# The edge-counting stage of a graph layer: six slots per group fixed, weight transform pieces between the counts, counts finished two tiles later, element passes moved off GpSimd

## The edit

Six chunks per group are unrolled in place of four, and a pass of the loop takes two more in place of four. A transform of one tile is cut into eight pieces, six of them set between the unrolled counts and two after the loop. Turning the next tile comes right after the loop. VectorE's split of a tile's counts is done in the tile after next, and the degree products are taken along inside the tiles. Splitting the layer's weights and bias goes from GpSimd (three passes a piece) to one pass of ScalarE and one of VectorE, and the normalisation of the rows from GpSimd to ScalarE.

```diff
...
@@ -34,10 +34,13 @@
 NW = N // WD
 SRC_LOW = 256
 SRC_HIGH = 5
-SLOTS = 4
-PASS = VB * SLOTS
+LEAD = 6
+STEP = 2
+FIXED = VB * LEAD
+ROUND = VB * STEP
 RING = 10
 SUM_BANKS = (VB + 1) // 2
+TRANSFORM_LOW = (2, 8, 14, 20, 24)
...
-            def split_transform(k):
-                pool.wait_ge(wg_in[k % 2], 16 * (k // 2 + 1))
-                split(wg_hi[:, k, :], wg_lo[:, k, :], w_stage[:, k % 2, :], pool_chain, SPLIT * k)
-                if k + 2 < KD:
-                    pool.wait_ge(pool_chain, SPLIT * (k + 1))
-                    pool.dma_start(w_stage[:, k % 2, :], wg[:, k + 2, :]).then_inc(wg_in[k % 2], 16)
...
-            early = {0: range(0, 4), 1: range(4, KD)}
-            for b in range(NT):
-                for k in early.get(b, ()):
-                    split_transform(k)
-                if b == 2:
-                    pool.wait_ge(pool_chain, SPLIT * KD)
-                    pool.sem_inc(wg_split, 1)
-                    pool.dma_start(sel_stage, wsel).then_inc(sel_in, 16)
-                pool.wait_ge(rstd_ready, b + 1)
-                pool.tensor_scalar(xb[:, b % 2, :], xb[:, b % 2, :], mean2[:, b % 2:b % 2 + 1], rstd[:, b % 2:b % 2 + 1],
-                                   ALU.add, ALU.mult).then_inc(xn_ready, 1)
+            for k in range(2, KD):
+                pool.wait_ge(wg_split, k - 1)
+                pool.dma_start(w_stage[:, k % 2, :], wg[:, k, :]).then_inc(wg_in[k % 2], 16)
+            pool.wait_ge(wg_split, KD)
+            pool.dma_start(sel_stage, wsel).then_inc(sel_in, 16)
...
+            def low_of_transform(k):
+                dve.wait_ge(wg_high, k + 1)
+                dve.scalar_tensor_tensor(wg_lo[:, k, :], w_stage[:, k % 2, :], SW, wg_hi[:, k, :], ALU.mult, ALU.subtract)\
+                    .then_inc(wg_split, 1)
+
+            for k in range(2):
+                low_of_transform(k)
...
-            chain.step(dve.tensor_scalar(walk[:, 5:6], walk[:, 4:5], float(SLOTS), None, ALU.max))
+            chain.step(dve.tensor_scalar(walk[:, 5:6], walk[:, 4:5], float(STEP - LEAD), float(STEP), ALU.add, ALU.max))
             chain.step(dve.tensor_copy(walk_i[:, :], walk[:, 5:6]))
-            chain.step(dve.tensor_scalar(walk_i[:, :], walk_i[:, :], 2, None, ALU.logical_shift_right))
+            chain.step(dve.tensor_scalar(walk_i[:, :], walk_i[:, :], STEP.bit_length() - 1, None, ALU.logical_shift_right))
             dve.tensor_copy(walk[:, 6:7], walk_i[:, :]).then_inc(walk_ready, 1)
+            low_of_transform(2)
...
             def scale_of_tile(t):
+                par = t % 2
                 dve.wait_ge(std_ready, t + 1)
-                dve.reciprocal(rstd[:, t % 2:t % 2 + 1], std[:, t % 2:t % 2 + 1]).then_inc(rstd_ready, 1)
-
+                chain.step(dve.reciprocal(rstd[:, par:par + 1], std[:, par:par + 1]))
+                dve.tensor_tensor(offset2[:, par:par + 1], mean2[:, par:par + 1], rstd[:, par:par + 1], ALU.mult)\
+                    .then_inc(rstd_ready, 1)
+
+            def low_of_bias():
+                dve.wait_ge(bias_high, 2)
+                dve.scalar_tensor_tensor(bias_rows[32:33, :], bias_f32[32:33, :], SW, bias_rows[32:33, :], ALU.mult,
+                                         ALU.subtract).then_inc(bias_rows_ready, 1)
+
+            scale_of_tile(0)
             dve.wait_ge(plan_ready, 1)
             block_keys(0)
             following = rounds_of(dve, 0)
             firsts = firsts_of(dve, 0)
             for b in range(NT):
                 rounds, before = following
-                for v in range(VB):
-                    for s in range(SLOTS):
-                        number = SLOTS * v + s
-                        slot, again = number % RING, number // RING
-                        if b:
-                            dve.wait_ge(hot_used[slot], PASS // RING * before + PASS // RING * b + again)
-                        elif again:
-                            dve.wait_ge(hot_used[slot], again)
-                        one_hot(slot, firsts[v] + s, v, b % 2)
-                    if v == 0:
-                        scale_of_tile(b)
-                    if v == 3:
+                for number in range(FIXED):
+                    v, s = divmod(number, LEAD)
+                    slot, again = number % RING, number // RING
+                    if b:
+                        dve.wait_ge(hot_used[slot], ROUND // RING * before + FIXED // RING * b + again)
+                    elif again:
+                        dve.wait_ge(hot_used[slot], again)
+                    one_hot(slot, firsts[v] + s, v, b % 2)
+                    if number == 4:
                         low_of_turned(b, 0, 6)
-                if b >= 1:
-                    add_self(b - 1)
-                with dve.Fori(0, rounds) as i:
-                    for v in range(VB):
-                        for s in range(SLOTS):
-                            number = SLOTS * v + s
-                            slot, again = number % RING, number // RING
-                            column = nc.s_assert_within(
-                                firsts[v] + SLOTS * (i + 1) + s, 0, ECOLS - 1,
-                                skip_runtime_bounds_check_because="the plan keeps every first chunk that far from the end")
-                            dve.wait_ge(hot_used[slot], PASS // RING * before + PASS // RING * i + PASS // RING * (b + 1) + again)
-                            one_hot(slot, column, v, b % 2)
+                    if number == 12 and b >= 2:
+                        a_low(b - 2)
+                    if number == 16 and b + 1 < NT:
+                        scale_of_tile(b + 1)
+                    if b == 0 and number in TRANSFORM_LOW:
+                        low_of_transform(3 + TRANSFORM_LOW.index(number))
+                    if b == 0 and number == 26:
+                        low_of_bias()
                 if b + 1 < NT:
                     block_keys(b + 1)
                     following = rounds_of(dve, b + 1)
+                with dve.Fori(0, rounds) as i:
+                    for number in range(ROUND):
+                        v, s = divmod(number, STEP)
+                        slot = number % RING
+                        column = nc.s_assert_within(
+                            firsts[v] + STEP * i + (LEAD + s), 0, ECOLS - 1,
+                            skip_runtime_bounds_check_because="the plan keeps every first chunk that far from the end")
+                        dve.wait_ge(hot_used[slot], ROUND // RING * before + ROUND // RING * i + FIXED // RING * (b + 1))
+                        one_hot(slot, column, v, b % 2)
+                if b + 1 < NT:
                     firsts = firsts_of(dve, b + 1)
                 if b >= 1:
-                    a_low(b - 1)
+                    add_self(b - 1)
+            a_low(NT - 2)
...
+            def high_of_transform(k):
+                act.wait_ge(wg_in[k % 2], 16 * (k // 2 + 1))
+                act.activation(wg_hi[:, k, :], w_stage[:, k % 2, :], ACT.Copy, scale=SW).then_inc(wg_high, 1)
+
+            def normalise_tile(t):
+                par = t % 2
+                act.wait_ge(rstd_ready, t + 1)
+                act.activation(xb[:, par, :], xb[:, par, :], ACT.Identity, bias=offset2[:, par:par + 1],
+                               scale=rstd[:, par:par + 1]).then_inc(xn_ready, 1)
+
+            for k in range(2):
+                high_of_transform(k)
             act.wait_ge(const_in, 32)
             tile_statistics(0)
+            high_of_transform(2)
+            normalise_tile(0)
+            high_of_transform(3)
+            high_of_transform(4)
+            tile_statistics(1)
+            high_of_turned(0, 0, 6)
+            for k in range(5, KD):
+                high_of_transform(k)
+            act.wait_ge(bias_step, 2)
+            act.wait_ge(bias_in, 32)
+            for row in (0, 32):
+                act.activation(bias_rows[row:row + 1, :], bias_f32[row:row + 1, :], ACT.Copy, scale=SW).then_inc(bias_high, 1)
             for b in range(NT):
+                if b >= 1 and b + 1 < NT:
+                    tile_statistics(b + 1)
                 if b + 1 < NT:
-                    tile_statistics(b + 1)
-                high_of_turned(b, 0, 6)
+                    normalise_tile(b + 1)
+                for part in range(SUM_BANKS):
+                    take_sums(b, part)
+                if b + 1 < NT:
+                    high_of_turned(b + 1, 0, 6)
...
+            def degrees(b):
+                pe.wait_ge(a_lo_ready, b + 1)
+                for t in range(NT):
+                    pe.matmul(ps[:, 5, t:t + 1], aT_hi[:, b, t, :], ones16[:, 0:1], start=(b == 0 and t == 0), stop=False,
+                              skip_group_check=True)
+                    last = pe.matmul(ps[:, 5, t:t + 1], aT_lo[:, b, t, :], ones16[:, 0:1], start=False,
+                                     stop=(b == NT - 1), skip_group_check=True)
+                if b == NT - 1:
```

(72 more changed lines are left out.)

## The computation

```python
edge_index = jnp.stack([src, dst])                       # 40000 edges, sorted by dst, 1250 nodes
x = x + _L0_gnn_ref(_layernorm(x), edge_index, W, b)
# _L0_gnn_ref: with one self loop per node added to the edges
h = jnp.einsum('nd,od->no', x, W) + b                    # 1250 x 1024 by 1024 x 1024
deg = jnp.zeros((num_nodes,)).at[row].add(1.0)
norm = deg[row] ** -0.5 * deg[col] ** -0.5
out = jax.ops.segment_sum(norm[:, None] * h[col], row, num_segments=num_nodes)
...
x = x + _L0_ffn_ref(_layernorm(x)[None], ...)[0]         # attention with gated experts, then an MLP
```

## The kernel as it stood

| quantity | value |
|---|---|
| time, median of 3 (lowest to highest) | 3087.05 us (3083.89 to 3087.12) |
| profiled execution, time | 3082.53 us |
| profiled execution, span | 3080.7 us |
| PE / DVE / ACT / POOL busy, whole span | 93% / 65% / 43% / 15% |
| first one-hot of the first tile starts | 30.64 us |
| stretch 240 to 260 us: PE, DVE, ACT busy, granted clock | 14.84, 10.33, 4.35 us, 0.88 |
| stretch 260 to 280 us: PE, DVE, ACT busy, granted clock | 18.64, 14.88, 2.69 us, 0.78 |
| first degree product starts | 362.44 us |
| first scaling of `dis` after the degrees (DVE, chain) | 368.51 us |

### One profiled run, no edit

One profiled execution on the slowest core, in us unless ns is written; L12 is line 12 of the kernel. 1 busy time (PEld: TensorE's weight loads), 2 busy tenths in 40 slices (PEclk: granted clock), 3 DMA queues, 4 the chain that ended last, 5 costly groups with the idle time before them and its releaser, 6 DMA issues.

```text
span 3080.7 us, 53806 instructions
## 1 busy us (share of the span) xinstructions
PE 2866.2 (93%) x20209; PEld 1617.2 (52%) x20209; DVE 2001.9 (65%) x4490; ACT 1313.1 (43%) x2591; POOL 476.8 (15%) x334
## 2 busy tenths in 40 slices
PE   2878797799999999999999999999999999999988
PEld 1333354455555555555555556565655555555544
DVE  7656567475748575757666666757575757575875
ACT  1121244262626353535344444535353626262463
POOL 6000101220202020111111111111010202020430
PEclk9877799899999999999999999999999999999999
DMA  3211122521203030202020212121111212020344
GB/s 99 76 55 57 48 67 73 122 71 26 76 21 87 16 89 15 82 19 78 23 74 26 71 30 67 42 55 46 51 54 43 62 35 69 28 75 21 101 93 116
DMA packets 94387, 181.66 MB, mean 59 GB/s; under 512 B 8450, under 2 KB 56118, under 8 KB 94012
## 3 DMA queue, kind: packets, MB, share of 16 engines
q1 hardware_dynamic: 46170, 120.87, 13.1%
q10 hardware_dynamic: 43794, 41.93, 5.6%
q0 software_dynamic: 4176, 15.49, 2.4%
HBM read 160.98 MB, written 22.40 MB: 60 GB/s over the span
## 4 chain that ended last, share of the span: by engine, by line
PE 77%; DVE 15%; ACT 3%; issue 3%; DVEq 1%; DMA 1%; POOL 0%; SPq 0%; ACTq 0%; POOLq 0%
PE ps L1767 24%; PE ps L1734 24%; PE ps L1752 7%; PE ps L1598 4%; PE ps L1831 4%; PE ps L1796 2%; PE ps L1815 2%; PE ps L1816 2%; DVE pT L1145 2%; PE ps L1908 2%; DVE mx L1138 1%; PE ps L1886 1%; DVE h_lo L919 1%; DVE og L1171 1%; DVE vt L1128 1%
## 5 line engine op out<-in xcount | busy, mean ns | idle before, releaser
L1767 PE MATMUL ps<-wqkv_hi,xT_hi 128*128 128x512 f16 x1280 | 486.1, 380 | 3.2 <-DVE v L1117 3.2
L1734 PE MATMUL ps<-wo_hi,og_hi 128*128 128x512 f16 x1280 | 485.2, 379 | 2.9 <-DVE arena L1220 1.5
L1767 PE MATMUL ps<-wqkv_lo,xT_hi 128*128 128x512 f16 x1280 | 485.8, 379 | 0.0
L1767 PE MATMUL ps<-wqkv_hi,xT_lo 128*128 128x512 f16 x1280 | 485.6, 379 | 0.0
L1734 PE MATMUL ps<-wo_hi,og_lo 128*128 128x512 f16 x1280 | 485.0, 379 | 0.0
L1734 PE MATMUL ps<-wo_lo,og_hi 128*128 128x512 f16 x1280 | 484.9, 379 | 0.0
L1440 ACT ACTIVATE p<-ps,consts 125x500 f32<-125x500 f32 x400 | 269.2, 673 | 257.6 <-PE ps L1816 159.4
L769 POOL TENSOR_TENSOR wo_lo<-stage,wo_hi 128x1024 f16<-128x1024 f32 x64 | 150.7, 2355 | 1335.5 <-ACT stage L1475 1335.5
L1145 DVE TENSOR_TENSOR pT<-p,pT 125x500 f16<-125x500 f32 x400 | 299.0, 763 | 78.4 <-ACT pT L1442 78.4
L1151 DVE SCALAR_TENSOR_TENSOR arena<-ps,arena 125x512 f32<-125x512 f32 x312 | 214.3, 687 | 98.1 <-PE ps L1734 96.6
L1442 ACT ACTIVATE pT<-ps,consts 125x500 f16<-125x500 f32 x400 | 270.3, 676 | 0.0
(11 more groups left out here) (274 smaller groups left out, 5030.8 us busy)
## 6 DMA issues: line engine op xcount, KB each, us to landing
stage<-wqkv SPq DMA_DIRECT2D x128, 320.0 KB, 2.9
go_b<-goT_dram ACTq DMA_DIRECT2D x160, 250.0 KB, 4.2
stage<-wo SPq DMA_DIRECT2D x64, 512.0 KB, 3.9
xb<-x SPq DMA_DIRECT2D x20, 448.0 KB
a_dram<-h_hi SPq DMA_DIRECT2D x10, 560.0 KB
h_lo<-a_dram SPq DMA_DIRECT2D x10, 560.0 KB
x_dram<-xb SPq DMA_DIRECT2D x10, 500.0 KB
x_dram<-rowvecs POOLq DMA_DIRECT2D x10, 500.0 KB, 21.1
```

The costliest lines, as they stand in the source:

```text
L1734: last = pe.matmul(ps[:, 6 + half, :], o_part_[:, j % 2, k, a, :], w_part[:, k, half * HALF:(half + 1) * HALF], start=(k == 0 and o_part_ ...
L1767: last = pe.matmul(ps[:, values_bank(i), :], x_part[:, k, i, :], w_part[:, k, 2 * P:WQKV], start=(k == 0 and x_part is xT_hi and w_part is ...
```

## Forecast, written ahead of the run

The prediction took VectorE and TensorE taking turns in the counting stage as the bound, with a tile going from 30.6 to 26 us. Savings of 41 + 10 + 4 = 55 us gave 3032 us, range 3008 to 3062.

## Measured

New time over old: 0.9668, so faster.

The changed kernel takes 2983.5 us (2982.67 to 2984.56, 4 runs) against 3086.64 us (3083.89 to 3087.12, 4 runs): ratio 0.9668, 95% interval 0.9653 to 0.9683. That is 103 us less, where 55 us were forecast. Nearly all of the difference lies in the counting stage. Its marks in the two traces are the five closing products of a tile's counts (the 125x1 matmuls, L1633 before, L1671 after) and the reciprocal behind the degrees.

The account below looks back on a forecast made before the run.

Parts of the forecast that it names:

- the period of a tile: Counting stage: a tile falls from 30.6 us to 26 us, so nine tiles save about 41 us.
- The 3 us: Counting stage: allowance between VectorE's some 23 us and the 26 us period, as part of the work stays at half clock.
- The 23 us: VectorE's need per tile: 14.4 us of chunks, about 3.7 us of other passes, about 5 us for seven register loads.
- The old period of 30.6 us: Counting stage before: the same four-matmul step at 98.71 us and, eight tiles later, at 343.46 us.
- both engines take turns waiting, and interleaving recovers it: Counting stage: VectorE held 41.8 us by TensorE, TensorE 51.5 us by VectorE; only the overlap changes, nine tiles save about 41 us.
- nothing is saved in the count of chunks: Counting stage: with six fixed slots a tile still has 40 chunks, 30 fixed and one pass of 10.
- moving passes off GpSimd saves 10 us in the first tile: First tile: one-hots last up to 2.14 us while GpSimd splits weights; moving that work saves some 10 us.
- The waits for staged weights: First tile: a cost, with eight low passes of 1.2 us, already paid within the some 10 us saved.
- the degree products save 4 us: Between 362.44 and 368.51 us: taking the degree products along saves about 4 us of the 6 us.
- slower, if the clock falls for whole tiles: Counting stage: TensorE's 19 us become about 35 us a tile, kernel near 3110 us; chance of slower 0.08.
- The rest of the kernel: Outside the counted savings: it does not move.

## Looking back

### Why the prediction was right in direction and too small in size

**The main cause of the measured time.** VectorE, which writes the one-hots, stopped waiting for the other engines. Over the nine tiles behind the first its idle time fell from 105.4 us to 36.0 us and its busy time by 7.8 us; that is 77.2 of the 99.8 us between the two profiled spans. Of the 69.4 us of idle time, 41.3 us are its wait for TensorE to free one-hot buffers (41.8 us before, 0.5 us after). Another 25.1 us lie at and around the low half of the counts (the second 16-bit half of a tile's counts, which needs ScalarE's high half): wait and register loads together fell from 60.3 to 35.2 us. The last 2.9 us are a wait for ScalarE's high half of the turned rows. It now works through a tile in 17.6 us of work and 3.9 us of register loads, almost without a wait.

Undone singly, the place of the low half weighs most: made at the end of the next tile again, and not behind thirteen chunks of the tile after it, the kernel took 3026.3 us in place of 2983.5 us, and 42.1 us of waiting came back at just that instruction. With the transform put back into lumps alone it took 3005.1 us, with ScalarE's eviction of the counts put back to last place alone 3000.6 us, and with all three 3078.5 us. As the parts cost more together than singly, no fixed share of the gain belongs to one of them.

**The step that failed: the period of a tile.** The prediction put it at 26 us, from some 23 us of work for VectorE plus 3 us because part of TensorE's work stays at half clock. It is 21.6 us. So the nine tiles gained 77.2 us and not 41 us, which is 36 of the 48 us that the forecast of 55 us missed.
- The 3 us were the wrong kind of term. TensorE's slow stretch is still there (a granted clock of 0.53 to 0.62 behind a loop, that is, near 1.2 GHz) but in the inner tiles nobody waits for it. With every tile turned twice, 72 transposes more, seven inner tiles took 153.98 us in place of 153.47 us. In the kernel before, VectorE waited, through ScalarE, for matmuls that ran at half rate: four of them took 1.88 us at 253.30 us, and VectorE stood 6.88 us until 257.90 us. With only the low half put back to the end of the next tile, that wait was back at 5.3 us a tile, behind four matmuls of 1.91 us, where a tile of the changed kernel without a slow stretch has 1.03 us. So what the low clock costs hangs on whether somebody waits; no run holds the clock apart, so its own share of the old period is not known. The page "TensorE: Matmul & The Clock Gate" of the Trainium skill, section Terms, puts the penalty of throttled time at that time multiplied by the share of the clock that is missing. For TensorE's own work the durations here roughly agree (1.91 against 1.03 us); for the kernel it came to nothing in the inner tiles. Only in the last tile does the chain pass through half-rate matmuls: that tile took 20.72 us at a granted clock of 0.89, and 19.49 us at 1.00 with the doubled turns.
- The 23 us were about 1.5 us too many: busy time and register loads together are 21.5 us. The loads make most of that, 3.9 us where the sum had 5 us.

The old period of 30.6 us was read rightly, though from a step of twelve matmuls and not four. Over all nine tiles the mean was 30.2 us, as the first of them took 26.9 us; this made the forecast gain 4 us larger than its own step allows.

**Step: both engines take turns waiting, and interleaving recovers it.** Right as far as it goes: the wait for buffers fell from 41.8 to 0.5 us, and with lumps alone 17.9 us of it came back. But the prediction saw only the two engines' waits for each other through the one-hot buffers. It left out VectorE's wait for ScalarE at the low half, which with the register loads inside it was 54.8 us; undoing that change alone cost twice what the lumps did (42.8 against 21.6 us).

**Step: nothing is saved in the count of chunks.** Right: 360 in nine tiles, before and after.

**Step: moving passes off GpSimd saves 10 us in the first tile.** It was too small a term: the first tile's counts ended 16.1 us earlier. With these passes alone put back they ended 12.8 us later; the other 3.3 us were not taken apart. These are the one-hots of the first tile before:

```profile
L917 DVE TENSOR_SCALAR h_hi<-h_hi,edges 125x256 f16<-125x256 f16 x40 | 25.5, 637 | 5.2 <-issue 5.2
L919 DVE TENSOR_SCALAR h_lo<-h_hi,keys 125x128 f16<-125x128 f16 x40 | 20.2, 504 | 0.0
```

and after:

```profile
L905 DVE TENSOR_SCALAR h_hi<-h_hi,edges 125x256 f16<-125x256 f16 x40 | 11.2, 279 | 6.9 <-issue 6.9
L907 DVE TENSOR_SCALAR h_lo<-h_hi,keys 125x128 f16<-125x128 f16 x40 | 10.3, 257 | 0.0
```

The waits for staged weights, for which the prediction took some of the gain off, hardly occur: VectorE's only idle time ahead of these one-hots is 6.9 us of "issue". And with the passes put back each later tile took 0.8 us more, which wasn't counted. The Trainium skill, "GPSIMD Engine Reference", section Key points, says that GpSimd shares its SBUF interfaces with VectorE, and that VectorE instructions in a two-port mode or with two SBUF inputs contend with it. The stretched one-hots fit that; no run here shows in which mode they run.

**Step: the degree products save 4 us.** Right: from the first degree product behind the last tile to the reciprocal it was 5.8 us before (362.44 to 368.26 us) and 1.6 us after (264.92 to 266.52 us), 4.2 us less. But the whole stretch from the last count to the reciprocal fell by 8.5 us, from 25.07 to 16.54 us. The other 4.3 us were left out of the sum: the counts' way through DRAM began 8.1 us behind the last count before (343.19 to 351.29 us) and 1.6 us after (249.98 to 251.60 us), as ScalarE evicts them first. With that order alone put back the stretch was 3.0 us longer.

**Step: slower, if the clock falls for whole tiles.** It did the opposite: over the nine tiles 0.80 before, 0.95 after.

The rest of the kernel didn't move by more than its own spread (2712.4 and 2714.4 us from the reciprocal to the end).

### What to carry to other kernels

When a change makes one engine the only one that paces a stage, take the new period from that engine's work and sequencer time alone; a slow clock or a late operation on another engine counts only as far as somebody waits for it. Look for the wait that passes through a third engine: VectorE stood behind ScalarE, which stood behind the last matmuls, and moving that dependent pass behind thirteen chunks of the following tile weighed more, when undone alone, than the finer interleaving (42.8 against 21.6 us). A wait can also hold other work of the same engine, such as register loads; what it gives back is less than its length. Fixes of this kind need not add up: three that cost 81.5 us when undone singly cost 95 us together.

### What the runs showed of the hardware

- TensorE's granted clock falls behind a sparse stretch of counts in the changed kernel too, in about every second tile (busy for 2.18 of the 4 us from 136 us, then a clock of 0.69 from 140 to 144 us). This doesn't lengthen an inner tile: the one from 141.67 to 163.26 us, with the low stretch at its start, took 21.6 us, the one from 75.79 to 97.93 us, without one, 22.1 us.
- One GpSimd pass over 125x1024 numbers per tile, 1.2 us long on the mean, lengthened each later tile by 0.8 us when it was put back, two thirds of its length. VectorE's first one-hots took 106.5 us over nine tiles with it and 100.5 us without.
- Reading a number of the plan into a register takes VectorE's sequencer 304 ns (median of 50, L581 after), and 183 ns more follow for arithmetic on it. Seven of these per tile are an estimated 3.4 us of the 3.9 us in which VectorE stands without a wait.
- The same code behind the stage took 2712.4 to 2718.3 us in eight profiled kernels, so a difference under 6 us in the whole time says nothing of this stage; the marks inside the trace do.
